# Cross-attention and a top-2 expert FFN on one core: routing constants, weight rounding and two kinds of products placed elsewhere

### Which function is being tuned?

```python
def reference(x, ctx, Wq, bq, Wk, bk, Wv, bv, Wg, W1, b1, W2, b2):
    x = x + attention(layernorm(x), ctx, Wq, bq, Wk, bk, Wv, bv)
    xf = layernorm(x).reshape(T, D)
    gates = softmax(xf @ Wg.T)
    topw, topi = top_k(gates, 2)
    C = round(2 * T * 1.05 / E)
    # pos: how many earlier choices, first choices before second ones, took the same expert
    # a choice with pos >= C is dropped
    buf[e, pos] = xf[token]
    y = gelu(buf[e] @ W1[e] + b1[e]) @ W2[e] + b2[e]
    return x + sum over the two choices of topw * y[e, pos]
```

### What was edited?

- All routing constants are built on GpSimd ahead of the first step, instead of one part in each of steps 0 to 8; the fill of `gathered` moves behind the steps.
- The two slot tables `iota_slot` are scaled on ScalarE ahead of the steps, instead of in steps 4 and 5.
- ScalarE rounds the first expert's weights in steps 14 to 21 instead of 8 to 15.
- The tile-number products of chunks 0 to 2 (`token_tiles`) and all gate products (`gate_rows`) run on GpSimd instead of VectorE. TensorE waits for the former by a semaphore of their own.

```diff
@@ gpsimd
-            const(pool.memset(gathered[:], 0.0))
             pool.wait_ge(consts, n)
...
+            def token_tiles(chunk, k):
+                pool.wait_ge(tile_hot_made, 2 * chunk + k + 1)
+                if chunk > 1:
+                    pool.wait_ge(hot_free, 2 * (chunk - 2) + k + 1)
+                pool.tensor_tensor(tokens_hot[:, chunk % 2, k, 1], tile_hot[:, chunk % 2, k], tile_no[:, k, CH * chunk:CH * (chunk + 1)].rearrange("p (o n) -> p o n", o=1).to_broadcast([P, NT, CH]), ALU.mult).then_inc(token_tiles_made, 1)
+
+            def gate_rows(batch):
+                first = 2 * (batch - 1) % RR
+                pool.wait_ge(ginv_made, batch)
+                inv = ginv[:, batch % 2].rearrange("p (t o) -> p t o", o=1).to_broadcast([P, 4, E])
+                pool.tensor_tensor(rows[:, first:first + 2, :, D:ROW].rearrange("p n t e -> p (n t) e"), gexp[:, 4 * (batch - 1):4 * batch].rearrange("p t e -> p t e"), inv, ALU.mult).then_inc(rows_gated, 1)
+
+            for part in (2, 0, 1, 3, 4, 5, 6, 7, 8):
+                routing_constants(part)
+
             def step1(s):
-                if s < 9:
-                    routing_constants(s)
...
+                if batch_due(s, 1) is not None:
+                    gate_rows(batch_due(s, 1))
+                for k in range(TOP_K):
+                    if routing_due(s, 3 + k) is not None:
+                        token_tiles(routing_due(s, 3 + k), k)
 
             for s in range(STEPS):
                 step1(s)
+            token_tiles(CHUNKS - 2, 1)
+            gate_rows(TILES // 4)
+            pool.memset(gathered[:], 0.0).then_inc(gathered_zeroed, 1)
+            pool.wait_ge(gathered_zeroed, 1)
@@ scalar
+            act.wait_ge(routing_consts, 1)
+            for k in range(TOP_K):
+                act.activation(iota_slot[:, k], iota_odd[:], ACT.Copy, scale=(0.5 / P, -0.5 / P)[k]).then_inc(iota_scaled, 1)
...
-                if 4 <= s < 4 + TOP_K:
-                    act.wait_ge(routing_consts, 4)
-                    act.activation(iota_slot[:, s - 4], iota_odd[:], ACT.Copy, scale=(0.5 / P, -0.5 / P)[s - 4]).then_inc(iota_scaled, 1)
...
-                if 8 <= s < 16:
-                    if s == 8:
+                if s >= STEPS - 8:
+                    i = s - (STEPS - 8)
+                    if i == 0:
                         act.wait_ge(w1_in, 16)
-                    if s == 12:
+                    if i == 4:
                         act.wait_ge(w2_in, 16)
-                    (w1_high, w2_high)[s // 4 - 2](0, 0, s % 4)
+                    (w1_high, w2_high)[i // 4](0, 0, i % 4)
@@ vector
             def one_hots(chunk, k):
                 tile_ones(chunk, k)
-                slot_ones(chunk, k)
-                tile_numbers(chunk, k)
+                ins = slot_ones(chunk, k)
+                if chunk < CHUNKS - 1:
+                    ins.then_inc(hot_made, 1)
+                else:
+                    tile_numbers(chunk, k)
...
-                if gated is not None:
-                    gate_rows(gated)
...
-            gate_rows(last)
@@ tensor, add_to_table
                 pe.wait_ge(token_rows_made, 2 * chunk + k + 1)
+                pe.wait_ge(token_tiles_made, min(2 * chunk + k + 1, 2 * (CHUNKS - 1)))
```

More of the change, by code:

```diff
@@ L250, in xattn_moe @@
         mean_col_made = sem("mean_col_made")
+        gathered_zeroed = sem("gathered_zeroed")
+        token_tiles_made = sem("token_tiles_made")
         same_choice_made = sem("same_choice_made")
@@ L847, in slot_ones @@
             def slot_ones(chunk, k):
-                dve.tensor_tensor(slot_hot[:, chunk % 2, k], iota_slot[:, k], over(slot_lo[:, chunk, k], P), ALU.is_equal)
+                return dve.tensor_tensor(slot_hot[:, chunk % 2, k], iota_slot[:, k], over(slot_lo[:, chunk, k], P), ALU.is_equal)
             def tile_numbers(chunk, k):
@@ L878, in gate_inverse @@
                 dve.reciprocal(ginv[:, batch % 2], gsum[:, batch % 2]).then_inc(ginv_made, 1)
[L880 to L885, removed]
             def gate_logits(batch):
```

### Where does the old version spend its time?

The page is one execution under the profiler, slowest core; times in us unless marked ns, Lnnn a source line. Parts: engine busy times, 40 slices in busy tenths (PEclk is TensorE's granted clock), DMA queues, the critical chain, the costliest instruction groups (busy, mean ns, idle before and its releaser), DMA issues. The chain is left out here.

```text
span 550.5 us, 11269 instructions
## 1 busy us (share of the span) xinstructions
PE 508.2 (92%) x3575; PEld 480.1 (87%) x3577; DVE 320.9 (58%) x910; ACT 249.8 (45%) x597; POOL 262.6 (48%) x309
## 2 busy tenths in 40 slices
PE   5998876899999999999999999999999999999960
PEld 4876653489999999999999999999999999999960
DVE  4578978846655575556556646664566556645410
ACT  1688953334453454445444534543454344443310
POOL 5578654070354535554544544454445464542332
PEclk8999995599999999999999999999999999999995
DMA  7646433144444245224441552445245223321221
GB/s 220 210 134 187 144 117 138 40 100 157 104 87 101 38 117 135 46 48 111 121 62 33 121 128 43 99 74 119 47 115 125 50 42 54 49 44 14 30 23 20
DMA packets 41777, 50.18 MB, mean 91 GB/s; under 512 B 6167, under 2 KB 37495, under 8 KB 41743
## 3 DMA queue, kind: packets, MB, share of 16 engines
q0 software_dynamic: 14944, 18.05, 19.8%
q1 hardware_dynamic: 25439, 31.18, 18.0%
q10 hardware_dynamic: 1360, 0.53, 0.4%
HBM read 32.14 MB, written 17.59 MB: 90 GB/s over the span
## 5 line engine op out<-in xcount | busy, mean ns | idle before, releaser
L532 POOL DMA_INDIRECT out_dram<-y_out,unit_token x72 | 119.3, 1658 | 200.9 <-DMA out_dram<-y_out,unit_token 101.1
L669 ACT ACTIVATE h_f<-bank,b1T 128x384 f32<-128x384 f32 (+1 forms) x192 | 107.1, 559 | 193.7 <-PE bank L1288 192.4
L1030 DVE CAST h_hi<-h_f 128x384 fp32r<-128x384 f32 (+1 forms) x192 | 71.8, 374 | 172.4 <-ACT h_f L669 171.3
L1305 PE MATMUL bank<-w_hi,h_hi 128*128 128x256 f32 (+1 forms) x576 | 164.2, 285 | 0.0
L1307 PE MATMUL bank<-w_hi,h_lo 128*128 128x256 f32 (+1 forms) x576 | 162.2, 282 | 0.0
L1306 PE MATMUL bank<-w_lo,h_hi 128*128 128x256 f32 (+1 forms) x576 | 162.1, 281 | 0.0
L1284 PE MATMUL bank<-in_hi,w_hi 128*128 128x384 f32 (+1 forms) x384 | 125.5, 327 | 0.1
L1288 PE MATMUL bank<-in_lo,w_hi 128*128 128x384 f32 (+1 forms) x384 | 125.3, 326 | 0.0
L1285 PE MATMUL bank<-in_hi,w_lo 128*128 128x384 f32 (+1 forms) x384 | 125.3, 326 | 0.0
L1306 PEld LDWEIGHTS bank<-w_lo,h_hi 128*128 128x128 f32 (+1 forms) x576 | 104.5, 182 | 0.7
L1307 PEld LDWEIGHTS bank<-w_hi,h_lo 128*128 128x128 f32 (+1 forms) x576 | 104.8, 182 | 0.0
(11 more groups left out here) (161 smaller groups left out, 546.0 us busy)
## 6 DMA issues: line engine op xcount, KB each, us to landing
w_raw<-in_L_ffn_W_dram SPq DMA_DIRECT2D x16, 1024.0 KB, 5.5
rows_scratch<-rows SPq DMA_DIRECT2D x8, 528.0 KB
out_dram<-x SPq DMA_DIRECT2D x16, 256.0 KB
x_sb<-in_x_dram SPq DMA_DIRECT2D x15, 256.0 KB, 3.5
out_dram<-y_out,unit_token POOLq DMA_INDIRECT x72, 3.9
b_wide<-in_L_ffn_b_dram SPq DMA_DIRECT2D x8, 128.0 KB, 3.2
gathered<-rows_scratch,unit_token POOLq DMA_INDIRECT x63, 3.1
wq_sb<-in_L_xattn_Wq_dram ACTq DMA_DIRECT2D x1, 256.0 KB, 3.8
```

The lines of the kernel that those rows point to most:

```text
L532: pool.indirect_dma_start(out[:, :], bass.IndirectOffsetOnAxis(ap=unit_token[0:n_rows, u, j:j + 1], axis=0), y_out[0:n_rows, j, :], None, ...
L669: act.activation(h_f32[:, chunk % 3, 0:N], ps_up[chunk % 3][:, 0:N], ACT.Gelu, bias=cols(b1T, HC * e + c, 1)).then_inc(gelu_made, 1)
L1030: dve.tensor_copy(h_hi[u % 2][:, c, 0:N], h_f32[:, chunk % 3, 0:N]).then_inc(h_hi_made, 1)
L1305: pe.matmul(to, hi, w2_hi[par][:, c, :], start=(c == 0), stop=False)
```

### What were the times without the change?

| | |
|---|---|
| median of three runs | 552.37 us (550.52 to 553.11) |
| the profiled execution's own time | 552.28 us |
| its span in the profile | 550.5 us |
| PE, PEld busy | 508.2 us (92%), 480.1 us (87%) |
| DVE, POOL, ACT busy | 320.9 us (58%), 262.6 us (48%), 249.8 us (45%) |

### Faster or slower?

The kernel needs nearly the same time, 0.45% more.

| | before | after |
|---|---|---|
| median of 17 runs | 551.29 us | 553.51 us |
| lowest to highest | 550.22 to 553.11 us | 552.40 to 555.93 us |
| ratio after/before, 95% interval | | 1.0045 (1.0034 to 1.0056) |
| the profiled execution's own time | 552.28 us | 555.93 us |
| its span | 550.5 us | 554.1 us |

A forecast was written before the change was run, and what follows sets the result against it. No FFN unit can start until the routing table is finished, at about 110 us, and TensorE is busy without a break afterwards, so pair steps and table decide: 552.4 - 2.8 - 2.5 = 547.1 us, range 543.8 to 550.5 us.

The forecast's parts named there:

- 2.8 us gained in the early steps: Steps 4 to 11: without constants and weight casts, 26.1 us becomes 23.1 us plus some 0.2 us for gate products.
- 2.5 us from a relieved VectorE: From step 12 on, VectorE sets the pace and loses tile-number and gate products, together 4.3 us, of which 2.5 us count.
- The way to end slower that the prediction named: Tile products on GpSimd take 2.0 us; four of six delay table matmuls and the count, adding 7.8 us, for 554.9 us.
- the forecast's 3.3 us: Steps 4 to 11: GpSimd's pair work sets the pace, without idle time, at 3.3 us a step.
- Moving constants ahead: Ahead of the pairs: constants move into time in which GpSimd and ScalarE idle, so nothing was charged for them.

### Why was the prediction wrong?

The forecast was 547.1 us, from 2.8 us gained in the early steps and 2.5 us from a relieved VectorE. The kernel went from 551.29 to 553.51 us instead. **The main cause is the tile-number products on GpSimd: with these six products alone put back on VectorE the kernel took 549.72 us, so they cost 3.7 us; moved alone in the kernel before, they made it 1.0% slower (556.09 us).** They cost it in two ways: they come late for TensorE, and VectorE's instructions wait inside them.

- The step that failed is the relief of VectorE by six tile products of 0.45 us and eight gate products of 0.2 us, counted as 2.5 us gained. It counted only work taken away. A VectorE instruction that reads two tiles from SBUF did not run beside such a GpSimd product: the first instruction of the choice of experts, 0.2 us before, took 1.1 to 1.2 us in three of its four places and ended within 0.1 us of GpSimd's product. In the four kernels with such products on GpSimd all 18 VectorE instructions of this kind that started inside one, more than 0.1 us before its end, lasted at least until its end. Behind the last step two held instructions cost 1.68 us, and the two products taken away there gave back 0.7 us. A spare product on GpSimd that nobody waited for cost 2.5 us, 1.9 us of it in two held instructions. What the gate products gave is not settled: with them on VectorE as well the time was 0.4 us higher, inside the intervals.
- What the trace shows: beside the same products a tensor_reduce stayed at 0.18 us, while a tensor_tensor of two SBUF tiles grew from 0.19 to 0.92 us. Beside the fill, which only writes, a scalar_tensor_tensor of two SBUF tiles stayed at 0.17 us, while a one-input tensor_scalar grew from 0.17 to 0.92 us. The Trainium skill, SBUF — State Buffer, section Who interferes with whom, states this: VectorE's second input comes through a read interface shared with GpSimd, a two-input instruction contends with a GpSimd instruction that reads SBUF and not with one that only writes, a copy or tensor_scalar in a two-port mode contends with any, and who starts first holds it for the whole instruction. The trace agrees for the two-input instructions, held by the product and not by the fill; for the tensor_scalar it agrees if that ran in a two-port mode, which no trace shows.
- The way to end slower that the prediction named, products that delay the table matmuls, was part of the truth. It priced a product at 2.0 us, scaled from a row that is no fill but a one-input tensor_scalar; a product took 1.15 us, or 1.53 us when VectorE's 16-bit compare ran already. TensorE waited in two of six places: 1.30 us in step 14, behind which the granted clock fell to 0.50 and the next matmuls took 3.4 instead of 1.95 us, and 0.88 us ahead of the count of chunk 2. With the products at the head of GpSimd's steps these waits were gone and the time was 551.35 us, 2.3 of the 3.7 us lower, while VectorE's held instructions were not fewer (five instead of four).
- The 2.8 us of the early steps were 1.5 us: the seven steps took 24.6 us in all six kernels with the constants ahead, and 26.1 and 26.2 us in the two without. GpSimd's pace was not the limit. The first three steps take 4.12, 4.01 and 3.57 us with GpSimd idle ahead of each pair: there ScalarE waits for TensorE, which has the value products, the matmuls that clear the table and those on zeros ahead in its queue and is busy 6.87 of 7 us from 29 to 36 us. The last four take 3.23 us each, near the forecast's 3.3 us by luck: TensorE is busy all of these 12.93 us, and GpSimd's pairs, 3.30 to 3.51 us apart, fall behind. Before, GpSimd too ran without idle time only from 36 us on, and ScalarE was busy 13.59 of 14 us from 38 to 52 us, with three weight casts of 0.6 us in them; these last four steps gave 1.1 of the 1.5 us.
- Moving constants ahead cost nothing, as charged: they end at 15.1 us and the first pair needs GpSimd at 17.2 us. The fill of `gathered`, the buffer for the gathered rows, was not priced at all. It went the other way, behind the steps, and holds the rounding of the last chunk's tile numbers for 0.75 us. With the fill ahead of the steps and the tile products also back, the kernel took 549.04 us, 0.7 us less than with the products back alone; the intervals overlap, so these 0.7 us are only likely.

From the kernel before to the kernel after the ratios make three parts, at 551 us: constants, casts and gate products with the fill out of the way give -1.9 us (0.9966, 0.9951 to 0.9980), the fill takes back some 0.6 us, the tile products 3.7 us. Each part is the difference of two neighbouring kernels, so they add up to the measured 2.5 us (1.0045) by construction, but for rounding, and their sum says nothing about the parts.

### What carries over to other kernels?

Work moved from VectorE to GpSimd is not free for VectorE: look which VectorE instructions with two SBUF inputs, and beside a fill which tensor_scalar, will start while GpSimd's long instruction runs, and count its remaining time onto each of them that lies on the path. A held instruction shows as a longer one, not as idle time, so compare an instruction's duration with its own others (0.2 against 1.1 us) and its end with GpSimd's. And when a product gets a new maker that works in order, ask where in that engine's step it stands: 1.15 us of work behind a pair's 3.3 us came too late for TensorE in two of six places, and at the head of the step in none.

### What did the runs show of the hardware?

The granted clock did not fall at the same places in all profiled executions. Each of the eight traces has a pause of 1.53 to 1.72 us without a matmul in step 11. In two of them the clock was 0.50 behind it: in the kernel after, from 52 to 54 us, where pT of step 12 came 6.68 us behind that of step 11, and in the kernel with the fill ahead and the tile products back. In the other six it stayed at 1.00; in the kernel before, the pause was 1.69 us and the step took 5.19 us. The kernel with the fill ahead and the tile products back had its profile in its slowest run (553.72 us; the other nine took 548.39 to 550.48 us), and there the matmuls on zeros took 1.70 us in step 11 and in step 13 against 0.93 us elsewhere, and these two steps 2.8 us more than in the kernel with the fill behind. So pauses of this size were followed by either clock, and that can be some 3 us in the time of one kernel.

How much of the measured 2.2 us (2.5 us by the ratio) passes through the clock was not isolated. At the same mean clock the kernel after is no less slow: its five runs with a mean granted clock of 0.957 have a median of 553.46 us, and the eight runs of the kernel before at 0.957, taken beside the experiments, one of 550.92 us.
